# Masked attention over 4096 nodes: one maximum per block of queries in place of two, an 11-slot ring whose low parts overwrite the weights, all low parts on VectorE

## The diff under test

A chunk becomes a whole block: one running maximum over 8 groups, one fold, one turn, one search and one spread per block; the sum of a block stays in PSUM over all 8 groups and is taken once, straight into the total. The ring has 11 slots in place of 8, and the low part is written over the weights in the slot, so a slot is refilled with -1e9 only after TensorE has weighed it. All low parts are on VectorE. A group's shift comes 8 steps after its mask, the exponential 9 and the weighing 10. The mask is loaded per group in place of per two groups. The self and global terms are put together apart from the total.

```diff
-CG = GB // 2
+RING = 11
-LAG_EXP = 4
-LAG_PV = 6
+LAG_EXP = 9
+LAG_PV = 10
...
-        mask_in = sb("mask_in", [P, 2, 2 * GW], U8)
+        mask_in = sb("mask_in", [P, 2, GW], U8)
...
-    ring = sb("ring", [P, GB, GW], FP32)
+    with ExitStack() as early:
+        ring = sb("ring", [P, RING, GW], FP32, early)
+    p_lo = sb("p_lo", [P, RING, GW], F32R)
     p_hi = sb("p_hi", [P, 2, GW], F32R)
-    p_lo = sb("p_lo", [P, 2, GW], F32R)
...
             for t in range(STEPS):                                  # TensorE
                 if t < NG:
                     scores(t)
-                chunk = t // CG - 1 if t % CG == 0 and 0 < t <= NG else None
+                chunk = t // GB - 1 if t % GB == 0 and 0 < t <= NG else None
                 if chunk is not None:
                     turn_top(chunk)
                 if t >= LAG_PV:
                     weigh(t - LAG_PV, 0)
...
             def low_parts(g):                                       # VectorE
                 dve.wait_ge(hi_ready, g + 1)
-                if g > 1:
-                    dve.wait_ge(pv_done, g - 1)
-                nc.vector.tensor_tensor(p_lo[:, 1], ring[:, g % GB], p_hi[:, 1], ALU.subtract).then_inc(lo_ready[1], 1)
+                nc.vector.tensor_tensor(p_lo[:, g % RING], ring[:, g % RING], p_hi[:, g % 2], ALU.subtract).then_inc(lo_ready, 1)
...
-            for t in range(STEPS + 6):                              # VectorE
-                i = t % CG
+            for t in range(STEPS + 8):
+                i = t % GB
                 if i == 0 and 0 < t <= NG:
-                    find_max(t // CG - 1)
+                    find_max(t // GB - 1)
                 if t < NG:
                     mask_scores(t)
-                    if i > 0:
+                    if i == GB - 1:
                         running_max(t)
-                    if i == CG - 1:
-                        fold_max(t // CG)
-                if i == 0 and 0 < t <= NG:
-                    shift_scores(t - 4)
-                    shift_scores(t - 3)
-                if i in (1, 2) and CG <= t < NG + CG:
-                    shift_scores(t - 3)
-                if LAG_EXP <= t < NG + LAG_EXP and t % 2 == 1:
+                        fold_max(t // GB)
+                if GB <= t < NG + GB:
+                    shift_scores(t - GB)
+                if LAG_EXP <= t < NG + LAG_EXP:
                     low_parts(t - LAG_EXP)
-                if (e := first_of(t, GB)) is not None:
-                    row_max(e)
-                if (e := first_of(t, GB + 4)) is not None:
+                if t < NG and 0 < i < GB - 1:
+                    running_max(t)
+                if (e := first_of(t, GB + 9)) is not None:
                     base(e)
-                    add_part(2 * e)
-                if (e := first_of(t, GB + 6)) is not None:
-                    add_part(2 * e + 1)
+                if (e := first_of(t, GB + 11)) is not None:
+                    add_part(e)
                     merge(e)
-                if (e := first_of(t, GB + 8)) is not None:
+                if (e := first_of(t, GB + 13)) is not None:
                     moments(e)
...
-            def low_parts(g):                                       # GpSimd
-                pool.wait_ge(hi_ready, g + 1)
-                if g > 1:
-                    pool.wait_ge(pv_done, g - 1)
-                nc.gpsimd.tensor_tensor(p_lo[:, 0], ring[:, g % GB], p_hi[:, 0], ALU.subtract).then_inc(lo_ready[0], 1)
-
             def refill(g):
-                if g + GB < NG:
-                    pool.wait_ge(lo_ready[g % 2], g // 2 + 1)
-                    fill(g % GB)
+                if g + RING < NG:
+                    pool.wait_ge(pv_done, g + 1)
+                    fill(g % RING)
```

More of the change, by code:

```diff
@@ L239, in _ @@
             sp.dma_start(q_raw[:], q_dram[0]).then_inc(q_loaded, 16)
-            sp.dma_start(mask_in[:, 0], mask[0, 0]).then_inc(mask_loaded[0], 16)
-            sp.dma_start(mask_in[:, 1], mask[0, 1]).then_inc(mask_loaded[1], 16)
+            sp.dma_start(mask_in[:, 0], mask[0, 0][:, 0:GW]).then_inc(mask_loaded[0], 16)
+            sp.dma_start(mask_in[:, 1], mask[0, 0][:, GW:2 * GW]).then_inc(mask_loaded[1], 16)
             for i in range(NL - 2, NL):
@@ L520, in attention @@
               q_raw, q_in, mask_in, q_loaded, q_hi_done, q_split, mask_loaded, last_stores):
-    ring = sb("ring", [P, GB, GW], FP32)
+    with ExitStack() as early:
+        ring = sb("ring", [P, RING, GW], FP32, early)
+    p_lo = sb("p_lo", [P, RING, GW], F32R)
     p_hi = sb("p_hi", [P, 2, GW], F32R)
-    p_lo = sb("p_lo", [P, 2, GW], F32R)
     top = sb("top", [P, GW], FP32)
-    part = sb("part", [P, QT, OW], FP32)
     total = sb("total", [P, QT, OW], FP32)
@@ L532, in attention @@
     y_rows = sb("y_rows", [P, QT, D], FP32)
-    tops = sb("tops", [P, 2, QT, 4], FP32)
+    tops = sb("tops", [P, 2, QT, 3], FP32)
     neg_max = sb("neg_max", [P, QT], FP32)
-    part_w = sb("part_w", [P, QT, 4], FP32)
+    part_w = sb("part_w", [P, QT, 3], FP32)
     rden = sb("rden", [P, QT], FP32)
@@ L552, in attention @@
     exp_done, hi_ready = sem("exp_done"), sem("hi_ready")
-    lo_ready = [sem("lo_even"), sem("lo_odd")]
-    part_taken, part_added, base_made = sem("part_taken"), sem("part_added"), sem("base_made")
-    tops_full, negmax_made, part_w_ready, g_part_made = sem("tops_full"), sem("negmax_made"), sem("part_w_ready"), sem("g_part_made")
+    lo_ready = sem("lo_ready")
+    part_taken, part_added, self_made, base_made = sem("part_taken"), sem("part_added"), sem("self_made"), sem("base_made")
+    tops_full, negmax_made, part_w_ready = sem("tops_full"), sem("negmax_made"), sem("part_w_ready")
     rden_made, merged, y_ready, stat_steps = sem("rden_made"), sem("merged"), sem("y_ready"), sem("stat_steps")
     rstd_steps, shift_ready, normed = sem("rstd_steps"), sem("shift_ready"), sem("normed")
-    TOPS = 5
+    TOPS = GB + 1
     STAT = 2 * QT
@@ L573, in _, with mask_group @@
                 sp.wait_ge(done, count)
[L575 to L579, removed]
+            def mask_group(g):
+                if g < NG:
+                    b, j = divmod(g, GB)
+                    sp.wait_ge(masked, g - 1)
+                    sp.dma_start(mask_in[:, g % 2], mask[b, j // 2][:, GW * (j % 2):GW * (j % 2 + 1)]).then_inc(mask_loaded[g % 2], 16)
             def rows_in(e):
@@ L591, in _ @@
             for b in range(NB + 3):
-                if 0 < b < NB:
-                    mask_piece(b, 1)
+                mask_group(GB * b + 2)
+                if 0 <= b - 3 < NB:
+                    sp.wait_ge(normed, QT * (b - 2))
+                    sp.dma_start(out_rows[b - 3], y_rows[:]).then_inc(y_stored, 16)
                 if b + 1 < NB:
@@ L596, in _ @@
                     sp.dma_start(q_raw[:], q_dram[b + 1]).then_inc(q_loaded, 16)
+                mask_group(GB * b + 3)
+                if 0 <= b - 2 < NB:
+                    x_in(b - 2)
+                mask_group(GB * b + 4)
+                if 0 <= b - 1 < NB:
+                    if b > 1:
+                        sp.wait_ge(part_added, b - 1)
+                    sp.dma_start(e_in[:], e_dram[b - 1]).then_inc(e_loaded, 16)
+                mask_group(GB * b + 5)
                 if 0 <= b - 1 < NB:
                     rows_in(b - 1)
[L599 to L611, removed]
+                for j in range(6, GB + 2):
+                    mask_group(GB * b + j)
             sp.wait_ge(y_stored, 16 * NB)
@@ L639, in spread_max @@
                 if c > 0:
-                    pe.wait_ge(shifted, CG * c)
+                    pe.wait_ge(shifted, GB * c)
                 for t in range(QT):
-                    own = tops[:, c // 2 % 2, t, c % 2:c % 2 + 1].broadcast_to([P, P])
+                    own = tops[:, c % 2, t, 0:1].broadcast_to([P, P])
                     last = nc.tensor.transpose(spread[:, P * t:P * (t + 1)], own, ident[:])
@@ L646, in weigh @@
             def weigh(p, half):
-                c, i = divmod(p, CG)
+                c, i = divmod(p, GB)
                 if half == 0:
-                    pe.wait_ge(lo_ready[p % 2], p // 2 + 1)
+                    pe.wait_ge(lo_ready, p + 1)
                     if i == 0 and c > 0:
@@ L657, in weigh @@
                         first = i == 0 and k == 0
-                        final = i == CG - 1 and k == GK - 1
+                        final = i == GB - 1 and k == GK - 1
                         nc.tensor.matmul(o[:, 0:VW], p_hi[:, p % 2, at], v_hi[:, tile], start=first, stop=False)
                         nc.tensor.matmul(o[:, 0:D], p_hi[:, p % 2, at], v_lo[:, tile], start=False, stop=False)
-                        last = nc.tensor.matmul(o[:, 0:VW], p_lo[:, p % 2, at], v_hi[:, tile], start=False, stop=final)
+                        last = nc.tensor.matmul(o[:, 0:VW], p_lo[:, p % RING, at], v_hi[:, tile], start=False, stop=final)
                 if half == 1:
@@ L680, in mask_scores @@
             def mask_scores(g):
```

(132 more changed lines are left out.)

## What the kernel has to compute

```python
lQ = masked_x @ Wlq;  lK = x @ Wlk;  lV = x @ Wlv + blv          # x, masked_x: 4096 x 256
gK = mean(x) @ Wgk;   gV = mean(x) @ Wgv + bgv
es = masked_x @ Wes;  eV = masked_x @ Wev + bev
local = where(adj, lQ @ lK.T * scale, -1e9)                      # 4096 x 4096
glob = (masked_x @ Wgq) @ gK.T * scale
m = max(max(local, axis=1), glob, es)
le, ge, ee = exp(local - m), exp(glob - m), exp(es - m)
denom = sum(le) + ge + ee
res = le / denom @ lV + ge / denom * gV + ee / denom * eV
y = x + maximum(res, masked_x)
out = (y - mean(y)) / sqrt(var(y) + 1e-5)                        # per row
```

## The kernel as it stood

| | before |
|---|---|
| median of 3 runs | 861.39 us (860.55 to 861.44) |
| profiled execution, its span | 861.94 us, 860.2 us |
| busy share of the span: TensorE, VectorE, ScalarE, GpSimd | 97%, 85%, 43%, 41% |
| VectorE, second fold of a chunk (L704), 32 times | 0.425 us each |
| VectorE, search in the turned maximum (L711), 32 times | 0.424 us each |
| GpSimd, low part of an even group (L885), 64 times | 2.651 us each |
| TensorE waits in the attention: for the fold, for VectorE's search, for low parts of GpSimd, for ScalarE's taking of a part | 3.4, 0.5, 1.6, 2.6 us in total |

### One profiled run, no edit

How to read it: one execution, slowest core, us unless ns; L and a number is a source line. 1 busy time by engine, 2 the same in 40 slices (tenths; PEclk the granted TensorE clock), 3 DMA queues, 4 the chain that set the end, 5 groups by cost and what they waited for, 6 DMA issues and landing times. The chain is left out here.

```text
span 860.2 us, 16466 instructions
## 1 busy us (share of the span) xinstructions
PE 836.0 (97%) x6790; PEld 826.1 (96%) x6790; DVE 727.0 (85%) x838; ACT 372.5 (43%) x508; POOL 348.9 (41%) x264
## 2 busy tenths in 40 slices
PE   8999899999999999999999999999999999999975
PEld 7898899999999999999999999999999999999974
DVE  5854697989898898989898989899898989898982
ACT  5533044454543534443545444453534354444443
POOL 5500354444444444334444434444434444443331
PEclk9999999999999999999999999999999999999988
DMA  8277210201121212102021112121110201110201
GB/s 287 87 238 267 98 50 14 86 27 50 52 61 37 75 38 68 44 26 87 25 71 41 50 38 74 38 74 37 52 60 26 87 26 52 60 51 25 63 14 37
DMA packets 40585, 57.92 MB, mean 67 GB/s; under 512 B 3520, under 2 KB 22080, under 8 KB 40512
## 3 DMA queue, kind: packets, MB, share of 16 engines
q1 hardware_dynamic: 40240, 56.64, 20.7%
q10 hardware_dynamic: 272, 0.26, 0.1%
HBM read 44.24 MB, written 12.65 MB: 66 GB/s over the span
## 5 line engine op out<-in xcount | busy, mean ns | idle before, releaser
L627 PE MATMUL s_ps<-q_in,k_hi 128*128 128x256 f32 x2048 | 373.1, 282 | 1.3 <-PEq L109 1.3
L627 PEld LDWEIGHTS s_ps<-q_in,k_hi 128*128 128x128 f32 x2048 | 315.8, 188 | 1.4 <-issue 1.4
L659 PE MATMUL o_ps<-v_hi,p_hi 128*128 128x258 f32 x1024 | 296.2, 289 | 4.2 <-ACT part L848 2.6
L661 PE MATMUL o_ps<-v_hi,p_lo 128*128 128x258 f32 x1024 | 290.0, 283 | 0.0
L660 PE MATMUL o_ps<-v_lo,p_hi 128*128 128x256 f32 x1024 | 289.2, 282 | 0.0
L627 PE MATMUL s_ps<-q_in,k_lo 128*128 128x256 f32 x1024 | 288.4, 282 | 0.0
L885 POOL TENSOR_TENSOR p_lo<-ring,p_hi 128x1024 fp32r<-128x1024 f32 x64 | 169.6, 2651 | 238.4 <-ACT p_hi L825 238.4
L825 ACT ACTIVATE p_hi<-ring 128x1024 fp32r<-128x1024 f32 x128 | 135.9, 1062 | 240.9 <-PE o_ps L661 239.7
L875 POOL MEMSET ring<- 128x1024 f32 x128 | 121.9, 955 | 246.5 <-DVE p_lo L726 186.7
L821 ACT ACTIVATE ring<-ring 128x1024 f32<-128x1024 f32 x128 | 134.9, 1054 | 185.8 <-DVE ring L720 185.3
L659 PEld LDWEIGHTS o_ps<-v_hi,p_hi 128*128 128x128 f32 x1024 | 194.7, 190 | 4.8 <-issue 2.8
(11 more groups left out here) (103 smaller groups left out, 629.3 us busy)
## 6 DMA issues: line engine op xcount, KB each, us to landing
mask_in<-in_mask SPq DMA_DIRECT2D x64, 256.0 KB, 2.8
self_values<-e_out SPq DMA_DIRECT2D x16, 260.0 KB, 3.0
e_in<-self_values SPq DMA_DIRECT2D x16, 260.0 KB, 2.7
stage<-in_xT SPq DMA_DIRECT2D x8, 512.0 KB, 6.8
stage<-in_mxT SPq DMA_DIRECT2D x8, 512.0 KB, 4.5
queries<-q_out SPq DMA_DIRECT2D x16, 256.0 KB, 3.6
q_raw<-queries SPq DMA_DIRECT2D x16, 256.0 KB, 3.0
mx_in<-in_mx SPq DMA_DIRECT2D x16, 256.0 KB, 3.6
```

Of the source, the lines that this page charges most:

```text
L627: last = nc.tensor.matmul(s_ps[:, j % 2, QB * k:QB * (k + 1)], a[:, c, at], q_in[:, b % 2, h, c], start=(n == 0), stop=(n == len(steps) - 1))
L659: nc.tensor.matmul(o[:, 0:VW], p_hi[:, p % 2, at], v_hi[:, tile], start=first, stop=False)
L661: last = nc.tensor.matmul(o[:, 0:VW], p_lo[:, p % 2, at], v_hi[:, tile], start=False, stop=final)
```

## Timing with the edit

New time over old: 1.0102, so slower.

With the change the kernel took 870.02 us (median of 4 runs, 868.16 to 871.89) against 861.41 us before (4 runs): a ratio of 1.0102, 95% interval 1.0083 to 1.0121. It is slower by 1.0%; the forecast was 853.5 us.

What follows compares the result with a forecast made beforehand. The prediction took TensorE to bound the kernel: 861.4 us minus 7.6 us for 64 turns fewer, with end and start about cancelling, gave about 853.5 us, range 846 to 864.

Steps and rivals of the forecast that it cites:

- the overlap: Lags of 9 and 10 steps and 11 slots absorb VectorE's merge step; a few tenths of a microsecond waiting in some blocks.
- The rival: VectorE does not fit and sets the pace at about 47.3 us a block, about 869 us; chance of slower 0.20.
- VectorE's load: VectorE per block: 42.4 us before, net plus 3.7 us, 46.1 us; just fits under the shorter block of 46.3 us.
- The saving on TensorE: Turns through the identity on TensorE: 4 of 8 per block go, 64 times 0.119 us, 7.6 us saved.
- The end: Behind the last scores: ten weighings remain instead of six, one chain of maxima; saves perhaps 2 us.
- the start: Start of the kernel: loses about as much as the perhaps 2 us saved at the end.

## Review

### Why the prediction was wrong: the work fitted, but one low part per block came too late

**The main cause.** The change makes every low part on VectorE, one step before TensorE weighs it, and in a block's last step VectorE's program has the mask, the maximum, two folds and a shift ahead of it. From the start of that mask to the end of the low part 6.0 us pass (438.44 to 444.46); from the end of the scores TensorE comes back for the low part after about 6.0 us too (437.44 to 443.4). With no slack, a delay of VectorE in that step is a wait of TensorE: VectorE entered the step 1.0 us after TensorE had gone on, and TensorE waited 1.1 us at each block's boundary. Blocks took 47.6 us in place of the 46.5 us that they take once the wait is gone. With nothing but the low part put ahead of the shift in that one step the kernel took 855.9 us in place of 870.0 us: the wait cost about 14 us, more than the change gained.

**The step that failed** was the overlap: the prediction said that lags of 9 and 10 steps and 11 slots absorb the step with the merge, and expected a few tenths of a microsecond of waiting in some blocks. The step with the merge was absorbed, no wait is seen behind it; the step left out was a block's last one, with the folds. The lags of 9 and 10 count from the scores. What counts for this wait is the distance between the low part and its weighing, and there the diff goes the other way: from two steps (4 and 6) to one (9 and 10). The wait was 1.1 us and came in every block from the third on. A greater distance would need another slot of the ring and another buffer for the high part, 4 KB a partition each; it was not tried.

**The rival had the number and not the mechanism.** The prediction also named a way to a slower kernel: VectorE has too much to do and sets the pace at 47.3 us a block, for 869 us. No row gave the 0.5 us a block that it added to the kernel before, and the time matched by luck. VectorE was idle for 19.7 of 200 us, mostly waiting for scores; 1.34 us more work per block, put where it stood idle for 1.96 us, left the time at 870.8 us, where a saturated engine would have added 15 times 1.34, 20 us; and putting the low part ahead of the shift, with no work removed, gave 14 us back.

**VectorE's load was over-estimated.** The prediction summed it to 46.1 us a block; busy were 180.34 of 200 us, 42.9 us a block, hardly more than the 42.4 us before. Means of the kernel before were taken as costs of the instructions. The prediction said that they overstate, through overlap and through GpSimd's subtractions, but gave that no number. Some means held waiting for GpSimd: those of the merge's two instructions fell from 1.33 to 0.48 us, that of the first running maximum from 1.56 to 1.22 us, when GpSimd's low parts beside them went. In the kernel before, the merge's first instruction in one block and GpSimd's low part, which began ahead of it:

```profile
398.32 2.31 DVE L758 SCALAR_TENSOR_TENSOR total<-total,rden,mx_in 128x256 f32<-128x256 f32 x1
```

```profile
397.56 2.79 POOL L885 TENSOR_TENSOR p_lo<-ring,p_hi 128x1024 fp32r<-128x1024 f32 x1 [2.29 <-ACT p_hi L825]
```

**Where the lateness came from.** About half of it went when a new collision of this kind was moved by one step. GpSimd's split of the next queries ran beside VectorE's addition of the rows, 1.77 us in place of 0.69. The two rows, from the timeline of the kernel after:

```profile
430.79 1.77 DVE L759 TENSOR_TENSOR total<-total,y_rows 128x512 f32<-128x512 f32 x1
```

```profile
429.96 2.04 POOL L868 TENSOR_TENSOR q_in<-q_raw,q_in 128x512 fp32r<-128x512 f32 x1
```

GpSimd ends at 432.00, and the addition 0.56 us later, about as if it had begun only then. With the split one step sooner the addition took 0.69 us, a running maximum paid instead (2.32 us), VectorE took up the last scores about 0.5 us after TensorE had gone on, the wait per block fell to about 0.7 us, and the kernel took 863.7 us. The Trainium skill, page "SBUF — State Buffer", section "SBUF: two separate sides", says that VectorE, in an instruction with two SBUF inputs, and GpSimd, in one that reads SBUF, hold a shared port pair exclusively, so that the later one blocks until the first is done. This case's traces agree: the addition began 0.83 us after the split and ended 0.56 us behind it, against 0.69 us alone.

**What was right.** The saving on TensorE was priced right. The prediction priced 64 turns fewer at 0.119 us each, 7.6 us. With even groups' low parts back on GpSimd and no wait at the boundary, blocks came every 46.34 us in place of 46.81, 0.47 us less for 4 fewer turns, which is 7.5 us in 16 blocks. That kernel took 851.9 us, 10.2 us less than the 862.1 us of before in runs made beside it; with all low parts on VectorE and only the low part put ahead of the shift it was 855.9 us, 6.2 us less. The forecast of 7.9 us less lies between the two. (861.4 minus 7.6 is 853.8, and not 853.5.)

**The end gave less than priced.** The prediction priced it at perhaps 2 us saved; the loss of about as much that it set against this at the start was not measured. From the last score to the end of the last weighing 30.1 us passed before, with six groups left to weigh, and 41.1 us after, with ten. Four groups more are 96 matmuls of 0.119 us, 11.5 us, so by this estimate the end came out 0.5 us shorter; with the low part put ahead of the shift it took 40.0 us, 1.6 us shorter. In the kernel after TensorE waited there for the folds and for low parts as well. Its granted clock was 0.50, the lower of its two levels (1.2 of 2.4 GHz), from 825 to 830 us, after a window from 820 to 825 us in which it had been busy for 2.16 of 5 us; the kernel before had two low windows, a mean of 0.66 from 825 to 830 us and of 0.68 from 835 to 840 us. With the low part ahead of the shift the clock was 1.00 in every window of 5 us from 800 to 845 us, though TensorE had gaps there too (busy for 3.29 us from 805 to 810 us). What the clock alone cost was not measured; in the window at 0.50 TensorE ran 26 matmuls, in one at 1.00 it ran 44, which is about 2 us for that window, an estimate.

### What to carry to other kernels

In a software pipeline over in-order engines, the slack of a hand-over is the distance between the producing and the consuming step, less what stands ahead of the product in its engine's program in its worst step; write that sum down for the busiest step, the one with reductions at a block's boundary, and not only the average load. An engine that is idle while another waits for it may have an order problem, and exchanging two of its instructions tests that. Before durations are summed for a changed schedule, look for instructions whose mean is longer than others of their size: they may hold another engine's time.

### What the runs showed of the hardware that was not expected

VectorE's instructions with two inputs in SBUF, the on-chip memory of the tiles, were held up by GpSimd's subtractions when they began while one ran, until about its end, and not at all by its fills. The addition of 128 x 512 took 0.69 us alone and 1.77 us behind a subtraction, the running maximum 1.21 and 2.32 us. The one that began first went first, and it worked the other way too: GpSimd's split of the next queries, a subtraction of 128 x 512, began at 429.96 while a running maximum ran, and took 2.04 us:

```profile
429.66 1.21 DVE L700 TENSOR_TENSOR top<-top,ring 128x1024 f32<-128x1024 f32 x1
```

Less the time until that maximum ended it took 1.13 us; one step sooner it took 1.48 us, and less the 0.34 us for which a low part still ran, 1.14 us. A fold that began while a fill ran kept its time, as the kernel after shows on VectorE and on GpSimd:

```profile
441.04 0.69 DVE L704 TENSOR_TENSOR top<-top 128x512 f32<-128x512 f32 x1
```

```profile
440.61 0.96 POOL L864 MEMSET ring<- 128x1024 f32 x1 [4.87 <-PE o_ps L663]
```

The Trainium skill, page "SBUF — State Buffer", section "SBUF: two separate sides", restricts the lock to GpSimd instructions that read SBUF. This agrees: a fill reads nothing, and the fold beside it took the usual 0.69 us.
